# Third stage of a transformer-like block: packed block-diagonals, all probabilities on GpSimd, the residual added by TensorE

## The edit

- The block-diagonals of keys and values are packed: 8 heads instead of 16 along the free axis, with features 0 to 63 holding heads 0 to 7 and features 64 to 127 holding heads 8 to 15. Products with them take 64 rows at a time, one for each half of the features; scores become four products of 128 columns, written to two banks of PSUM for each sample, values two products of 64 rows.
- TensorE computes the scores of sample `t + 1` in slot `t`, one slot earlier, and GpSimd makes the keys two slots ahead.
- GpSimd multiplies both halves of the probabilities in one instruction; VectorE's multiply goes. VectorE's order in a slot becomes subtraction, maxima of the next sample, sums, reciprocals. Maxima, reciprocals and probabilities have two buffers.
- TensorE adds the residual: a product of the identity and the residual starts the accumulation of the output. For that the first stage keeps the residual divided by the gate (`gate_inv`), and ScalarE's gate and bias write the final result; GpSimd's addition goes.

```diff
+        gate_inv = sb("gate_inv", NS)
...
         k2_t = sb("k2_t", NS, S)
         carve = carver(work)
-        k2_bd_of = [carve(H, S) for _ in range(2)]
-        v2t_bd = carve(H, S)
+        k2_bd_of = [carve(HPC, S) for _ in range(2)]
+        v2t_bd = carve(HPC, S)
         v2_t = carve(NS, S)
         v2w = carve(HC, D)
         e2_of = [carve(TT, HS) for _ in range(2)]
-        p2 = carve(TT, HS)
-        y2g = carve(T)
-        mx2 = carve(TT, H)
+        p2_of = [carve(TT, HS) for _ in range(2)]
+        mx2_of = [carve(HC, TT * HPC) for _ in range(2)]
         sum2 = carve(TT, H)
-        rsum2 = carve(TT, H)
+        rsum2_of = [carve(TT, H) for _ in range(2)]
         s2_rows, p2_t = prob, prob_t
...
             return x.rearrange("p (h s) -> p h s", s=S)
-        s2_ps_of = [bank(0, TT, HS), bank(6, TT, HS)]
+        s2_ps_of = [ps[:, n:n + HC, 0:TT * P] for n in (6, 2)]
+        v2w_ps = ps[:, 4:4 + HC, 0:D]
+        p2T_ps = bank(1, HC, T)
+        y2_ps = bank(0, T)
...
             def keep_residual(b):
                 wait(pool, ev["x1_ok"], b + 1)
-                nc.gpsimd.tensor_copy(xres[:, b, :], x1[:, :]).then_inc(ev["x1_kept"], 1)
+                nc.gpsimd.tensor_scalar(xres[:, b, :], x1[:, :], gate_inv[:, b:b + 1], None,
+                                        ALU.mult).then_inc(ev["x1_kept"], 1)
             def row_root2(b):
                 wait(pool, ev["mv2_ok"], b + 1)
...
             def keys(b):
                 wait(pool, f["s2_mm"], b - 1)
-                kb = k2_t[:, b:b + 1, :].broadcast_to([P, H, S])
-                nc.gpsimd.tensor_tensor(k2_bd_of[b % 2], kb, mask_j.unsqueeze(2).broadcast_to([P, H, S]),
+                kb = k2_t[:, b:b + 1, :].broadcast_to([P, HPC, S])
+                nc.gpsimd.tensor_tensor(k2_bd_of[b % 2], kb, mask_r.unsqueeze(2).broadcast_to([P, HPC, S]),
                                         ALU.mult).then_inc(f["k2bd_ok"], 1)
             def values2(b):
                 if first(b):
                     pool.wait_ge(v2_ok, 1)
                 wait(pool, f["v2w_mm"], b)
-                vb = v2_t[:, b:b + 1, :].broadcast_to([P, H, S])
-                nc.gpsimd.tensor_tensor(v2t_bd[:, :, :], vb, mask_j.unsqueeze(2).broadcast_to([P, H, S]),
+                vb = v2_t[:, b:b + 1, :].broadcast_to([P, HPC, S])
+                nc.gpsimd.tensor_tensor(v2t_bd[:, :, :], vb, mask_r.unsqueeze(2).broadcast_to([P, HPC, S]),
                                         ALU.mult).then_inc(f["v2bd_ok"], 1)
             def probs2(b):
                 wait(pool, f["rsum2_ok"], b + 1)
-                wait(pool, f["p2T_mm"], b)
-                nc.gpsimd.tensor_tensor(by_head(p2[:, 1, :]), by_head(e2_of[b % 2][:, 1, :]),
-                                        rsum2[:, 1, :].unsqueeze(2).broadcast_to([P, H, S]),
+                wait(pool, f["p2T_mm"], b - 1)
+                made, used, scale = (x.rearrange("p i q -> p (i q)") for x in (p2_of[b % 2], e2_of[b % 2], rsum2_of[b % 2]))
+                nc.gpsimd.tensor_tensor(by_head(made), by_head(used), scale.unsqueeze(2).broadcast_to([P, TT * H, S]),
                                         ALU.mult).then_inc(f["p2_ok"], 1)
-            def residual2(b):
-                wait(pool, f["y2g_ok"], b + 1)
-                xs = xres[:, b, :]
-                nc.gpsimd.tensor_tensor(xs, xs, y2g[:, :], ALU.add).then_inc(f["xo_ok"], 1)
-
             def slot2(t):
-                if exists(t + 1):
-                    keys(t + 1)
-                if exists(t - 3):
-                    residual2(t - 3)
+                if exists(t + 2):
+                    keys(t + 2)
                 if exists(t - 1):
                     probs2(t - 1)
                     values2(t - 1)
             pool.wait_ge(k2_ok, 1)
-            for t in range(-1, LAST2 + 1):
+            for t in range(-2, LAST2 + 1):
                 slot2(t)
         @block.scalar
...
             nc.scalar.activation(table_load[:, :], eps[:, 0:1], ACT.Exp)
-            halves2 = (("s2_half", "p2_half", "e2_half"), ("s2_ok", "p2_ok", "e2_ok"))
+            halves2 = (("s2_half", "e2_half"), ("s2_ok", "e2_ok"))
             def gated_outputs2(b):
                 wait(act, f["y2_mm"], b + 1)
-                wait(act, f["xo_ok"], b)
-                nc.scalar.activation(y2g[:, :], bank(4, T), ACT.Identity, bias=gate_bias[:, 1, b:b + 1],
-                                     scale=mod[:, 5, b:b + 1]).then_inc(f["y2g_ok"], 1)
+                nc.scalar.activation(xres[:, b, :], y2_ps, ACT.Identity, bias=gate_bias[:, 1, b:b + 1],
+                                     scale=mod[:, 5, b:b + 1]).then_inc(f["xo_ok"], 1)
             def probs2_copy(b):
                 wait(act, f["p2T_mm"], b + 1)
                 wait(act, f["y2_mm"], b)
-                nc.scalar.copy(p2_t[:, :, :], bank(1, HC, T)).then_inc(f["p2T_ok"], 1)
+                nc.scalar.copy(p2_t[:, :, :], p2T_ps).then_inc(f["p2T_ok"], 1)
             def values2_copy(b):
                 wait(act, f["v2w_mm"], b + 1)
-                nc.scalar.copy(v2w[:, :, :], bank(5, HC, D)).then_inc(f["v2w_ok"], 1)
+                nc.scalar.copy(v2w[:, :, :], v2w_ps).then_inc(f["v2w_ok"], 1)
             def exps2(b):
                 for i in range(TT):
-                    shifted, used, made = halves2[i]
+                    shifted, made = halves2[i]
                     wait(act, f[shifted], b + 1)
-                    wait(act, f[used], b - 1)
+                    wait(act, f["p2_ok"], b - 1)
                     nc.scalar.activation(e2_of[b % 2][:, i, :], s2_rows[:, i, :], ACT.Exp).then_inc(f[made], 1)
             def slot2(t):
...
                 wait(pe, f["k2bd_ok"], b + 1)
                 wait(pe, f["s2_ok"], b - 1)
                 for i in range(TT):
-                    ins = mm(s2_ps_of[b % 2][:, i, :], q_all[:, b, i * P:(i + 1) * P], k2_bd_of[b % 2])
+                    for c in range(HC):
+                        j, at = slice(c * JC, (c + 1) * JC), slice(i * P, (i + 1) * P)
+                        ins = mm(s2_ps_of[b % 2][:, c, at], q_all[j, b, at], k2_bd_of[b % 2][j, :, :])
                 ins.then_inc(f["s2_mm"], 1)
             def probs2_to_rows(b):
-                wait(pe, f["p2_half"], b + 1)
                 wait(pe, f["p2_ok"], b + 1)
                 wait(pe, f["p2T_ok"], b)
                 for c in range(HC):
                     for i in range(TT):
-                        ins = flip(ps[:, 1, c * T + i * P:c * T + (i + 1) * P], p2[:, i, c * P:(c + 1) * P])
+                        ins = flip(p2T_ps[:, c, i * P:(i + 1) * P], p2_of[b % 2][:, i, c * P:(c + 1) * P])
                 ins.then_inc(f["p2T_mm"], 1)
             def values2(b):
                 wait(pe, f["v2bd_ok"], b + 1)
                 wait(pe, f["v2w_ok"], b)
                 for c in range(HC):
-                    ins = mm(ps[:, 5, c * D:(c + 1) * D], v2t_bd[:, c * HPC:(c + 1) * HPC, :], part("c_wo"))
+                    j = slice(c * JC, (c + 1) * JC)
+                    ins = mm(v2w_ps[:, c, :], v2t_bd[j, :, :], part("c_wo")[j])
                 ins.then_inc(f["v2w_mm"], 1)
             def outputs2(b):
+                wait(pe, f["xo_ok"], b)
+                mm(y2_ps, ident, xres[:, b, :], True, False)
                 wait(pe, f["p2T_ok"], b + 1)
                 wait(pe, f["v2w_ok"], b + 1)
-                wait(pe, f["y2g_ok"], b)
                 for c in range(HC):
-                    ins = mm(bank(4, T), v2w[:, c, :], p2_t[:, c, :], c == 0, c == HC - 1)
+                    ins = mm(y2_ps, v2w[:, c, :], p2_t[:, c, :], False, c == HC - 1)
                 ins.then_inc(f["y2_mm"], 1)
             def slot2(t):
                 if t <= 2:
-                    keep_warm(4)
-                if exists(t):
-                    scores2(t)
+                    keep_warm(4, 0)
+                if exists(t + 1):
+                    scores2(t + 1)
                 if exists(t - 3):
                     outputs2(t - 3)
                 if exists(t - 2):
                     probs2_to_rows(t - 2)
                     values2(t - 2)
-            for t in range(0, LAST2 + 1):
+            for t in range(-1, LAST2 + 1):
                 slot2(t)
         @block.vector
...
                 v.tensor_tensor(bias_o[:, 1:2], bias_ps[:, 4:5], vec("d_bo"), ALU.add)
                 chain(v.tensor_tensor(bias_o[:, 2:3], bias_ps[:, 5:6], vec("c_bo"), ALU.add))
                 v.tensor_scalar(slot_o[:, :], part("slot_t"), bias_o[:, 1:2], None, ALU.add)
+                v.reciprocal(gate_inv[:, :], mod[:, 5, :])
                 v.tensor_scalar(gate_bias[:, 0, :], mod[:, 2, :], bias_o[:, 0:1], None, ALU.mult)
                 v.tensor_scalar(gate_bias[:, 1, :], mod[:, 5, :], bias_o[:, 2:3], None,
                                 ALU.mult).then_inc(ev["biases_ok"], 1)
...
             v.tensor_copy(v2_t[:, :, :], bank(5, NS, S)).then_inc(v2_ok, 1)
+            def sums2(b):
```

(63 more changed lines are left out.)

## What the kernel has to compute

```python
def _mha(q, k, v, Wq, bq, Wk, bk, Wv, bv, Wo, bo):
    qh = (q @ Wq + bq).reshape(Bq, Lq, H, dh)
    kh = (k @ Wk + bk).reshape(Bq, -1, H, dh)
    vh = (v @ Wv + bv).reshape(Bq, -1, H, dh)
    scores = jnp.einsum('bqhd,bkhd->bhqk', qh, kh) / jnp.asarray(np.sqrt(dh), q.dtype)
    attn = jax.nn.softmax(scores, axis=-1)
    out = jnp.einsum('bhqk,bkhd->bqhd', attn, vh).reshape(Bq, Lq, Dm)
    return out @ Wo + bo
...
gb = (2 * (gb >= 0) - 1) * jnp.maximum(jnp.abs(gb), 0.25)
...
x = x + ga * _L0_attn_ref(h, ...)
h = _layernorm(x, axis=-1) * (1 + cb) + sb
x = x + gb * _L0_ffn_ref(h, ...)      # its last step: out = _mha(x, o, o, c_Wq, ...)
return x
```

## The kernel as it stood

| third stage, engine and step | instructions | mean ns |
|---|---|---|
| TensorE, scores 128x256 (`work,h_all`) | 64 | 392 |
| TensorE, outputs 128x256 (`prob_t,work`) | 64 | 383 |
| TensorE, transposes 128x128 | 64 | 274 |
| VectorE, maxima of 128x512 (L1634) | 16 | 677 |
| VectorE, sums of 128x256 (L1629) | 32 | 405 |
| VectorE, reciprocals (L1639) | 16 | 338 |
| VectorE, subtraction 128x256 (L1644) | 32 | 383 |
| VectorE, first half of the probabilities (L1651) | 16 | 645 |
| ScalarE, gate and bias (L723) | 16 | 564 |
| ScalarE, copy of probabilities (L729) | 16 | 576 |
| ScalarE, copy of values (L733) | 16 | 381 |
| ScalarE, exponentials 128x256 (L740) | 32 | 418 |
| GpSimd, block-diagonal of keys (L468) | 16 | 616 |
| GpSimd, block-diagonal of values (L476) | 16 | 790 |
| GpSimd, second half of the probabilities (L483) | 16 | 632 |
| GpSimd, residual (L490) | 16 | 727 |

### One profiled run, no edit

One profiled execution on the slowest core, in us unless ns is written; L12 is line 12 of the kernel. 1 busy time (PEld: TensorE's weight loads), 2 busy tenths in 40 slices (PEclk: granted clock), 3 DMA queues, 4 the chain that ended last, 5 costly groups with the idle time before them and its releaser, 6 DMA issues.

```text
span 240.8 us, 5349 instructions
## 1 busy us (share of the span) xinstructions
PE 230.2 (96%) x1756; PEld 186.1 (77%) x1756; DVE 183.7 (76%) x634; ACT 135.4 (56%) x344; POOL 102.7 (43%) x204
## 2 busy tenths in 40 slices
PE   8799999999999999999999999989999989999983
PEld 7588777788788788779778877767557978888862
DVE  1668788987898898888758999744562599999980
ACT  2151457546656655654645556696554267677763
POOL 3212364553263263354124333101000379999982
PEclk9799999999999999999999999999999999999999
DMA  6897997937885575683755995000000001211111
GB/s 190 301 346 257 329 334 275 339 144 274 301 279 198 181 269 199 233 315 133 257 203 185 219 286 231 0 4 0 3 1 3 0 0 44 67 46 47 44 65 45
DMA packets 16443, 40.02 MB, mean 166 GB/s; under 512 B 1824, under 2 KB 4384, under 8 KB 14880
## 3 DMA queue, kind: packets, MB, share of 16 engines
q1 hardware_dynamic: 16416, 39.69, 47.9%
HBM read 20.71 MB, written 2.10 MB: 95 GB/s over the span
## 4 chain that ended last, share of the span: by engine, by line
PE 84%; DVE 5%; ACT 3%; issue 3%; DMA 2%; POOL 1%; SPq 1%; POOLq 0%; ACTq 0%; DVEq 0%
PE ps L757 68%; PE ps L760 16%; DMA x_in<-x_tok 2%; DVE mx L1272 1%; DVE ug L1602 1%; DVE work L1634 1%; ACT sw L701 0%; ACT prob_t L521 0%; DVE prob L1644 0%; ACT prob_t L729 0%; DVE st L1215 0%; SPq L313 0%; ACT val L553 0%; POOLq L86 0%; DVE work L1629 0%
## 5 line engine op out<-in xcount | busy, mean ns | idle before, releaser
L757 PE MATMUL ps<-work,sw 128*128 128x256 f32 x192 | 50.0, 394 | 0.5 <-ACT work L508 0.5
L760 PE MATMUL ps<-sw,work 128*128 128x128 f32 x258 | 42.7, 276 | 1.2 <-DVE work L1651 0.8
L757 PEld LDWEIGHTS ps<-work,sw 128*128 128x128 f32 x192 | 34.5, 193 | 7.1 <-issue 3.0
L760 PEld LDWEIGHTS ps<-sw,work 128*128 128x128 f32 x258 | 31.7, 142 | 10.3 <-DVE work L1651 1.4
L392 POOL TENSOR_TENSOR xres<-xres,gate_bias 128x256 f32<-128x256 f32 x16 | 9.8, 613 | 41.6 <-DVE work L1312 41.6
L383 POOL TENSOR_TENSOR ve<-mv,eps 128x2 f32<-128x2 f32 x33 | 6.5, 198 | 44.8 <-DVE mv L1220 35.3
L385 POOL TENSOR_TENSOR rs<-ve,half_neg 128x2 f32<-128x2 f32 x33 | 23.2, 702 | 2.6
L531 ACT ACTIVATE work<-ps,rsh 128x128 f32<-128x128 f32 x32 | 10.0, 364 | 21.5 <-POOL rsh L385 20.4
L757 PE MATMUL ps<-w,sw 128*32 128x256 f32 (+1 forms) x384 | 21.4, 348 | 0.2
L508 ACT ACTIVATE work<-ps,mod 128x256 f32<-128x256 f32 x16 | 9.0, 564 | 19.8 <-PE ps L757 15.2
L468 POOL TENSOR_TENSOR work<-k_t,sw 128x256 f32<-128x256 f32 x16 | 9.8, 616 | 23.9 <-DVE k_t L1618 23.2
(11 more groups left out here) (134 smaller groups left out, 534.7 us busy)
## 6 DMA issues: line engine op xcount, KB each, us to landing
w<-p SPq DMA_DIRECT2D x64, 257.5 KB, 2.7
w<-e_w SPq DMA_DIRECT2D x6, 1024.0 KB, 5.8
wg<-e_wg SPq DMA_DIRECT2D x4, 1024.0 KB, 5.2
out<-xres SPq DMA_DIRECT2D x16, 128.0 KB, 1.7
w<-e_w SPq DMA_DIRECT2D x1, 1280.0 KB, 8.8
xres<-x_feat SPq DMA_DIRECT2D x2, 512.0 KB, 6.4
xres<-x_feat SPq DMA_DIRECT2D x1, 1024.0 KB, 5.2
x_in<-e_b SPq DMA_DIRECT2D x4, 256.0 KB, 5.1
```

The lines of the kernel that those rows point to most:

```text
L757: return nc.tensor.matmul(dst, lhs, rhs, start=first, stop=last)
L760: return nc.tensor.transpose(dst, src, ident)
```

## Timing with the edit

The edit cost 1.3% of the run time.

The changed kernel takes 245.03 us (median of four executions, 244.46 to 245.80) against 242.12 us (241.31 to 245.44): the ratio is 1.0134, 95% interval 1.0078 to 1.0190, about 2.9 us more. The profiled execution took 245.56 us, its span is 243.8 us, 3.0 us longer than before.

The account below looks back on a forecast made before the run. The prediction took a two-slot loop over the score buffers to bound the third stage at 2.70 us per slot, TensorE waiting and the pace kept; 242.6 - 0.1 (end) - 0.9 (filling slots) = about 241.5 us, range 237.0 to 247.0.

Parts of the forecast that it names:

- the parts of the sum: Whole kernel: 242.6 us, less 0.1 at the end of the third stage and 0.9 in its filling slots, about 241.5 us.
- the wait that was to set the time: Third stage: TensorE, needing about 2.47 us a slot, would wait on a two-slot loop giving 2.70 us per slot.
- the residual's product: Third stage, TensorE: the residual adds 0.45 us to a slot, while packed scores and values fall by 0.67 us.
- a loop over the score buffers: Third stage: outputs, gate, copies, exponentials, sum, reciprocal, subtraction, scores, residual, outputs close over two slots; 5.27 us, with hand-overs about 5.4.
- the steady part: Third stage's steady run of slots: it keeps its pace, 2.70 us per slot against about 2.69 before.
- The prediction's way to the other side: Third stage: row-half products don't overlap, residual's 0.45 us comes on top for some fifteen slots, about 248.5 us; over 2% slower: 0.15.
- packed products at twice the rate: Third stage, TensorE: if row halves double the rate as column halves did, scores and values fall by 0.67 us a slot.
- The filling slots: Third stage's filling slots, bound by VectorE: shorter by some 0.3 us each, 0.9 us in the sum.
- its longer multiply: End of the third stage, last sample: GpSimd's multiply about 0.6 us longer, against 0.73 us saved by the dropped addition.

## Looking back

### Why the prediction was wrong

The forecast was 241.5 us, a little less than before; measured were 245.03 us, 1.3% more. The time lies in the stated range of 237.0 to 247.0 us, but only because the range is wide: the parts of the sum were off by 0.7 to 2.3 us each, and the wait that was to set the time isn't what set it.

**The step that failed.** The forecast had the residual's product cost nothing: TensorE was to need 2.47 us a slot and a loop over the score buffers 2.70, so that TensorE would wait and the steady part keep its pace. TensorE's own work measured 2.80 us, and a slot took 2.90 instead of 2.69.

**The main cause.** The residual, moved to TensorE, is 2.80 of the 3.32 us that the change costs, and the rest of the change, which was to pay for it, costs the other 0.52. Both are counted from a common mark, a piece of 30 matmul instructions in the first stage (at 115.55 us before, 115.23 after). With the residual alone put back (a plain copy in the first stage, GpSimd's addition at the end) the kernel took 1.0022 of before (0.9975 to 1.0069) instead of 1.0134 (1.0078 to 1.0190), and the trace was 2.80 us shorter behind the mark: 0.95 us in the first stage, from dividing the residual by the gate, and 1.85 us in the third. The identity product takes 0.54 us of a TensorE slot that was already full. The prediction's way to the other side had the residual come on top only if the products on row halves brought nothing; they brought a gain, and it came on top all the same.

**TensorE's own work was put too low.** The forecast made 2.47 us a slot of it, 2.69 less 0.67 for packed products at twice the rate plus 0.45 for the residual. The steps' starts add up to 2.80 us, and with ScalarE's exponentials moved ahead, which takes away TensorE's wait for a score buffer, every slot of the steady part measured 2.80. Three terms were mis-sized. The products on row halves took 0.87 instead of 1.31 us, two thirds and not half; the rate of two was read from products on column halves. The residual took 0.54 instead of 0.45 us and the transposes 0.53 instead of 0.44: with all products put back to 128 rows they took 0.43 and 0.44, so each change between 64 and 128 rows costs about 0.1 us. From the 2.61 us of TensorE's own work before: 2.61 - 0.44 + 0.54 + 0.09 = 2.80.

The Trainium skill, "TensorEngine Tiling (Array Packing)", Key Properties, says that a change of the tiling mode drains TensorE, and the trace agrees: two changes a slot, about 0.1 us each. Its table of Theoretical Speedup gives up to 2x for a dimension of at most 64; here the measured gain was 1.31 / 0.87 = 1.5 times.

**That TensorE would wait in a loop over two slots was right in kind, wrong in weight.** The loop (outputs, gate, two copies, exponentials, sums, reciprocal, subtraction, scores) was put at 5.4 us for two slots, with 0.13 us for the hand-overs. With the residual put back, where this loop sets the pace, two slots take 5.36 us, and the same steps were counted as 5.27 - 0.45 = 4.82 us: of the 0.54 us more, 0.19 are the scores (0.64 us instead of 0.45) and the rest hand-overs and ends of instructions. In the changed kernel two slots take 5.80 us, but 5.60 of them are TensorE's own work. So the loop costs 0.10 us a slot and TensorE's work another 0.11 over the 2.69 us of before.

**The filling slots came out the other way.** Below are the first and the last outputs on TensorE: before, in the changed kernel, and with the residual put back alone.

```profile
196.26 1.03 PE L757 MATMUL ps<-prob_t,work 128*128 128x256 f32 x4
...
236.10 1.10 PE L757 MATMUL ps<-prob_t,work 128*128 128x256 f32 x4 [0.51 <-ACT prob_t L729]
```

```profile
197.80 1.03 PE L753 MATMUL ps<-prob_t,work 128*128 128x256 f32 x4
...
239.89 1.10 PE L753 MATMUL ps<-prob_t,work 128*128 128x256 f32 x4
```

```profile
199.92 1.13 PE L761 MATMUL ps<-prob_t,work 128*128 128x256 f32 x4
...
239.90 1.10 PE L761 MATMUL ps<-prob_t,work 128*128 128x256 f32 x4 [0.57 <-ACT prob_t L733]
```

| us | second mark to first outputs | first to last outputs | last outputs to end |
|---|---|---|---|
| before | 10.08 | 39.84 | 4.70 |
| changed | 10.99 | 42.09 | 3.91 |
| residual put back | 10.46 | 39.98 | 4.70 |

The second mark is the last transpose of the second stage (186.18 us before, 186.81 in the changed kernel, 189.46 with the residual put back). The filling slots lost 0.91 us where the forecast gave them 0.9 less: 0.53 are the residual's product ahead of the first outputs, and 0.38 come with the rest of the change. From first to last outputs the change adds 2.25 us, 2.11 of them for the residual. From the last outputs to the end it saves 0.79 us, where the forecast had only 0.1: GpSimd's addition is gone from the end as foreseen, but its longer multiply was over before the last outputs.

**A step was left out altogether.** The forecast followed the third stage only. In the first, GpSimd's multiply by a value per partition takes 932 ns (median) where the copy took 397, the small steps of a sample's normalization on GpSimd wait behind it, and 0.95 us are lost before the third stage begins. With a plain copy instead (which leaves out the division by the gate) the stretch from the first mark to the second was 70.62 us, against 70.63 before and 71.58 in the changed kernel.

Sum behind the first mark: 0.95 + 0.91 + 2.25 - 0.79 = 3.32 us; the mark itself came 0.32 us earlier, in a stretch that varies from trace to trace, which leaves the 3.0 us between the two spans.

**Where the gain of the packing went.** With the residual put back, TensorE has about 2.26 us of work in a slot (values 0.32, scores 0.55, outputs 0.86, transposes 0.53), yet a slot takes 2.68 us, against 2.69 before: the scores wait for VectorE to free their buffer and the transposes for GpSimd's probabilities. With the packing undone as well (one execution), a slot takes 2.86 us, because GpSimd, which now makes all probabilities, is busy without a gap. So in this order packing about pays for what the move of the probabilities to GpSimd costs, and no more. What a slot would be with the loop over the score buffers open and no other one closed isn't shown: with the residual put back and the exponentials moved ahead, another loop, over GpSimd's addition and multiply and ScalarE's exponentials and gate, made it 3.09 us (one execution).

### What to carry to other kernels

On an engine that is full, count what every added and every split product takes from its start to the start of the next, and read a rate for a new form of product from that very form or give it a range; here the change between products of 64 and of 128 rows was a term of the sum too. When a step is handed to another engine, look also at what prepares it in an earlier stage: here 0.95 of 3.32 us lay there. When executions differ in their opening by more than the effect, compare stretches between marks that all kernels share.

### What the runs showed of the hardware

- On GpSimd, with 128x256 float32, a multiply by one value per partition (TENSOR_SCALAR) took 932 ns (median), an addition of two tensors with one value per partition spread out as the second tensor (TENSOR_TENSOR, L395 of the changed kernel) 613 ns (mean), and a copy 397 ns (median).
- Float32 products on 64 rows, two halves in turn, took 72 ns per instruction of 128 columns against 112 ns on 128 rows, by their starts; products on column halves had come to 82 against 158 ns by busy time. Each change between products of 64 and of 128 rows cost about 0.1 us.
- TensorE's opening varied: the eight traces, one of each kernel, reach the same piece of the first stage at 19.59 to 24.22 us and then agree to 0.02 us up to the first mark. From 12 to 16 us the granted clock was 0.50 (1.2 GHz), with 15 matmul instructions, in the kernel with the plain copy, and 1.00 (2.4 GHz), with 27, in the changed kernel. In the kernel with ScalarE's exponentials moved ahead it was 1.00 and yet only 15 matmul instructions ran in that window, so what rules the opening stays open.
